# Four message-passing layers on one core: more split blocks in layer three, and layer four's eighth tile moved behind three tiles of the next group

**Profile.** The page is one execution under the profiler, slowest core; times in us unless marked ns, Lnnn a source line. Parts: engine busy times, 40 slices in busy tenths (PEclk is TensorE's granted clock), DMA queues, the critical chain, the costliest instruction groups (busy, mean ns, idle before and its releaser), DMA issues.

```text
span 1237.2 us, 19147 instructions
## 1 busy us (share of the span) xinstructions
PE 1175.2 (95%) x5420; PEld 708.4 (57%) x5420; DVE 875.6 (71%) x1694; ACT 770.7 (62%) x1660; POOL 463.9 (37%) x397
## 2 busy tenths in 40 slices
PE   5999999999999899999999999999998999999995
PEld 4777777777777433333333346666665555565653
DVE  5665656656656899888989846667777677777774
ACT  5866676666666656666656334556655666667763
POOL 4644534434444456555565741222222200000000
PEclk8999999999999999999999999999999999999998
DMA  9999999999999767667676658888888477777771
GB/s 320 314 360 350 349 339 344 338 357 340 339 337 349 234 204 234 212 211 236 207 245 216 210 207 310 299 311 310 311 297 294 170 254 268 254 260 258 261 265 52
DMA packets 115557, 341.06 MB, mean 276 GB/s; under 512 B 7728, under 2 KB 17200, under 8 KB 99120
## 3 DMA queue, kind: packets, MB, share of 16 engines
q1 hardware_dynamic: 108672, 337.67, 79.7%
q10 hardware_dynamic: 6832, 2.76, 0.8%
HBM read 271.19 MB, written 69.21 MB: 275 GB/s over the span
## 4 chain that ended last, share of the span: by engine, by line
PE 38%; issue 22%; ACT 1%; POOL 1%; DVE 1%; POOLq 1%; DMA 0%; DVEq 0%; ACTq 0%
PE acc_ps L480 17%; PE t_ps L435 8%; PE t_ps L488 5%; PE t_ps L457 2%; PE t_ps L458 2%; PE t_ps L462 2%; PE e L322 1%; ACT split_hi_t L704 1%; PE e L383 1%; POOLq L1167 0%; PE e L390 0%; DMA ring<-kept 0%; POOL sc L1200 0%; ACT junk L621 0%; DVE h_new L813 0%
## 5 line engine op out<-in xcount | busy, mean ns | idle before, releaser
L1041 DVE TENSOR_TENSOR split_lo_t<-ring,split_hi_t 128x1024 fp32r<-128x1024 f32 (+1 forms) x128 | 225.9, 1766 | 119.9 <-PE t_ps L462 81.3
L1098 DVE TENSOR_TENSOR t_lo<-t_ps,t_hi 128x512 fp32r<-128x512 f32 x256 | 171.9, 687 | 145.8 <-ACT t_hi L778 145.5
L704 ACT ACTIVATE split_hi_t<-ring 128x1024 fp32r<-128x1024 f32 (+1 forms) x128 | 190.1, 1486 | 134.9 <-DMA ring<-kept 134.6
L480 PE MATMUL acc_ps<-att_p,nat_a 128*128 128x512 f32 x512 | 239.2, 605 | 2.7 <-POOL att_p L1256 1.6
L1223 POOL TENSOR_TENSOR t_out<-t_hi,t_lo 128x512 f32<-128x512 f32 x128 | 167.2, 1307 | 198.4 <-DVE t_lo L1098 186.6
L1256 POOL TENSOR_TENSOR att_p<-att_w,ring 128x512 f32<-128x512 f32 x128 | 163.2, 1292 | 120.5 <-PE acc_ps L480 54.4
L480 PEld LDWEIGHTS acc_ps<-att_p,nat_a 128*128 128x128 f32 x512 | 91.2, 189 | 143.4 <-issue 110.4
L1089 DVE SCALAR_TENSOR_TENSOR att_w<-t_ps,exp_ms,ring 128x512 f32<-128x512 f32 x252 | 171.6, 739 | 0.0
L778 ACT ACTIVATE t_hi<-t_ps 128x512 fp32r<-128x512 f32 x256 | 148.7, 602 | 35.5 <-PE t_ps L517 33.3
L517 PE MATMUL t_ps<-ident,ring 128*128 128x128 f32 x1024 | 156.9, 278 | 8.2 <-DMA ring<-in_adj_dram 8.2
L517 PEld LDWEIGHTS t_ps<-ident,ring 128*128 128x128 f32 x1024 | 130.8, 144 | 43.9 <-issue 9.2
(11 more groups left out here) (176 smaller groups left out, 1699.9 us busy)
## 6 DMA issues: line engine op xcount, KB each, us to landing
ring<-in_adj_dram SPq DMA_DIRECT2D x128, 1024.0 KB, 6.9
ring<-kept SPq DMA_DIRECT2D x128, 1024.0 KB, 4.8
kept<-t_out SPq DMA_DIRECT2D x128, 512.0 KB, 8.1
x_all<-in_x_dram SPq DMA_DIRECT2D x8, 256.0 KB, 8.8
out_dram<-x_new ACTq DMA_DIRECT2D x8, 256.0 KB, 5.4
w_nat<-in_L_gnn_W_ih_dram ACTq DMA_DIRECT2D x1, 192.0 KB, 4.7
w_nat<-in_L_gnn_W_hh_dram ACTq DMA_DIRECT2D x1, 192.0 KB, 6.6
w_nat<-in_L_gnn_W_msg_dram ACTq DMA_DIRECT2D x1, 64.0 KB, 3.1
```

The source lines that it names most:

```text
L480: nc.tensor.matmul(acc_ps[:, :], nat_a[:, jb, :], att_p[:, jb % PBUFS, :], start=jb == 0, stop=jb == BLOCKS - 1).then_inc(att_mm, 1)
L704: nc.scalar.activation(split_hi_t[:, k % 4, 0:SPLIT[p], :], ring[:, k % SLOTS, B - SPLIT[p]:B, :], ACT.Copy).then_inc(split_hi, 1)
L1041: nc.vector.tensor_tensor(split_lo_slot(p, k), ring[:, k % SLOTS, B - SPLIT[p]:B, :], split_hi_t[:, k % 4, 0:SPLIT[p], :].bitcast(F32), AL ...
L1098: nc.vector.tensor_tensor(t_lo[:, jb % LAG, :], t_ps[jb % LAG][:, :], t_hi[:, jb % LAG, :].bitcast(F32), ALU.subtract).then_inc(lo_ready, 1)
```

**Old kernel.**

- median of three runs: 1241.52 us (1238.56 to 1242.31)
- profiled execution: 1239.03 us, span 1237.2 us
- mean granted TensorE clock: 0.988
- TensorE busy: 1175.2 us, 95%
- VectorE busy: 875.6 us, 71%
- ScalarE busy: 770.7 us, 62%
- GpSimd busy: 463.9 us, 37%
- where the stages lie in the span: layer three about 745 to 946 us, layer four from there to the end

**Computes.**

```python
# layer three
adj_hat = adj + eye
d = (adj_hat.sum(1) + 1e-8) ** -0.5
out = relu(((d[:, None] * adj_hat * d[None, :]) @ x) @ W)

# layer four
XW = mobius_matvec(W, X)                  # X @ W and norms, artanh, tanh
sq = sum(XW * XW, -1)
gamma = 2 / max(1 - sq, EPS)
two_mean = (A_hat @ (gamma * XW)) / clamp_abs(A_hat @ (gamma - 1))
m = mobius_scalar_mul(0.5, two_mean)
AXW = mobius_scalar_mul(A_hat.sum(-1), m)
out = expmap0(relu(logmap0(AXW)))
```

**Change tried.**

`SPLIT` becomes a list by tile: in layer three the tiles k = 0, 5, 6 and 7 split three of their four blocks, the others two. In layer four the order of the first sixteen tiles changes: seven tiles of group 0, three of group 1, the eighth of group 0, then the rest of group 1. Two PSUM banks take turns for the denominator, and group 0's tail starts three tiles later. The steps of layer three's last tail, from the transposes of `h_new` on, stand at later tiles.

```diff
-        SPLIT = {L2: 2, L3: 4}
+        SPLIT = {L0: [B] * GROUPS, L2: [3 if k in (0, 5, 6, 7) else 2 for k in range(TILES)], L3: [B] * TILES}
...
         GCN_AT = {
-            "half": (1, 1), "gcn": (2, 2), "scaled": (3, 2), "keep_x": (4, 3), "norm": (4, 3), "hT": (8, 5), "h_t": (6, 4), "mx": (10, 7),
-            "xn2": (6, 5), "ss": (8, 6), "first": (9, 6), "ln": (10, 7), "second": (10, 7), "tanh": (11, 8), "third": (12, 8),
-            "source": (14, 8)}
+            "half": (1, 1), "gcn": (2, 2), "scaled": (3, 2), "keep_x": (4, 3), "norm": (4, 3), "hT": (8, 8), "h_t": (6, 6), "mx": (10, 10),
+            "xn2": (6, 5), "ss": (8, 7), "first": (9, 7), "ln": (10, 8), "second": (10, 8), "tanh": (11, 9), "third": (12, 9),
+            "source": (14, 10)}
+
+        LATE = 3
+        L3_TILES = [(0, k) for k in range(TILES - 1)] + [(1, k) for k in range(LATE)] + [(0, TILES - 1)]
+        L3_TILES += [(1, k) for k in range(LATE, TILES)] + [(g, k) for g in range(2, GROUPS) for k in range(TILES)]
+
+        def tile_at(p, g, at):
+            return L3_TILES[g * TILES + at] if p == L3 else (g, at)
+
+        def tiles_until(p, g, k):
+
+            return (AGG[p] - 1) * GROUPS * TILES + 1 + (L3_TILES.index((g, k)) if p == L3 else g * TILES + k)
+
+        def den_bank(g):
+            return (t_ps[3], t_ps[0])[g % 2]
...
                 layer, e = (p, g - back) if g >= back else (p - 1, GROUPS + g - back)
-                tails[layer](e, at + span * (back - 1))
+                late = LATE * span // TILES if layer == L3 and e == 0 else 0
+                tails[layer](e, at + span * (back - 1) - late)
...
-                    for q in range(B - SPLIT[p]):
-                        nc.tensor.matmul(acc[:, :], nat_b[:, k * B + q, :], ring[:, k % SLOTS, q, :], start=opens and q == 0, stop=False)
-                    tail(2 * k + 1)
+                    for q in range(B - SPLIT[p][k]):
+                        nc.tensor.matmul(acc[:, :], nat_b[:, k * B + q, :], ring[:, at % SLOTS, q, :], start=opens and q == 0, stop=False)
+                    tail(2 * at + 1)
...
                     if p == L3:
                         if k == 0:
-                            pe.wait_ge(den_free, GROUPS + g)
-                        if first:
+                            pe.wait_ge(den_free, GROUPS + max(group - 1, 0))
+                        if group == 0:
                             pe.wait_ge(q_ready, k + 1)
...
-                    if first:
+                    if group == 0:
                         pe.wait_ge(src_ready, AGG[p] * GROUPS + k + 1)
...
-                dve.wait_ge(tile_done, n * TILES)
+                dve.wait_ge(tile_done, tiles_until(p, e, TILES - 1))
```

More of the change, by code:

```diff
@@ L182, in split_lo_slot @@
         def split_lo_slot(p, k):
-            return split_lo_t[:, k % 2 * B:k % 2 * B + SPLIT[p], :]
+            return split_lo_t[:, k % 2 * B:k % 2 * B + SPLIT[p][k], :]
         SOURCE = {L2: (src_hi, src_lo), L3: (hyp_hi, hyp_lo)}
@@ L286, in body @@
                     if p in (L2, L3):
-                        sp.dma_start(ring[:, s, :, :], kept_tile(g, k)).then_inc(adj_in[s], 16)
+                        sp.dma_start(ring[:, s, :, :], kept_tile(*tile_at(p, g, k))).then_inc(adj_in[s], 16)
                     else:
@@ L420, in tail @@
                     ends(TAILS, p, g, at, 2 * TILES)
-                for k in range(TILES):
+                for at in range(TILES):
+                    group, k = tile_at(p, g, at)
                     acc = acc_a if k < TILES // 2 else acc_b
                     opens, closes = k % (TILES // 2) == 0, k % (TILES // 2) == TILES // 2 - 1
-                    tail(2 * k)
+                    tail(2 * at)
                     if not (p == L2 and first):
                         if k == 0:
-                            pe.wait_ge(half_free, (AGG[p] - 1) * GROUPS + g)
+                            pe.wait_ge(half_free, (AGG[p] - 1) * GROUPS + group)
                         elif k == TILES // 2:
-                            pe.wait_ge(acc_free, p * GROUPS + g)
+                            pe.wait_ge(acc_free, p * GROUPS + group)
                     if p == L2 and first:
                         pe.wait_ge(scaled_src, k + 1)
-                    tile_arrived(pe, p, g, k)
-                    for q in range(B - SPLIT[p]):
-                        nc.tensor.matmul(acc[:, :], nat_b[:, k * B + q, :], ring[:, k % SLOTS, q, :], start=opens and q == 0, stop=False)
-                    tail(2 * k + 1)
+                    tile_arrived(pe, p, g, at)
+                    for q in range(B - SPLIT[p][k]):
+                        nc.tensor.matmul(acc[:, :], nat_b[:, k * B + q, :], ring[:, at % SLOTS, q, :], start=opens and q == 0, stop=False)
+                    tail(2 * at + 1)
                     if p == L2 and k == 2:
@@ L446, in stored_body @@
                             j = k * B + q
-                            last = nc.tensor.matmul(den_ps[32 * q:32 * q + 32, :], q_all[:, j:j + 1].to_broadcast([P, 32]),
-                                                    ring[:, k % SLOTS, q, :], start=k == 0, stop=k == TILES - 1)
+                            last = nc.tensor.matmul(den_bank(group)[32 * q:32 * q + 32, :], q_all[:, j:j + 1].to_broadcast([P, 32]),
+                                                    ring[:, at % SLOTS, q, :], start=k == 0, stop=k == TILES - 1)
                         last.then_inc(den_mm, 1)
-                    if first:
+                    if group == 0:
                         pe.wait_ge(src_ready, AGG[p] * GROUPS + k + 1)
-                    pe.wait_ge(split_hi, ((AGG[p] - 1) * GROUPS + g) * TILES + k + 1)
+                    pe.wait_ge(split_hi, ((AGG[p] - 1) * GROUPS + g) * TILES + at + 1)
                     w_hi, w_lo = SOURCE[p]
-                    blocks = range(B - SPLIT[p], B)
+                    blocks = range(B - SPLIT[p][k], B)
                     for q in blocks:
-                        hi = split_hi_t[:, k % 4, q - B + SPLIT[p], :]
+                        hi = split_hi_t[:, at % 4, q - B + SPLIT[p][k], :]
                         nc.tensor.matmul(acc[:, :], w_hi[:, k * B + q, :], hi, start=opens and q == 0, stop=False)
                         nc.tensor.matmul(acc[:, :], w_lo[:, k * B + q, :], hi, start=False, stop=False)
-                    pe.wait_ge(split_lo, ((AGG[p] - 1) * GROUPS + g) * TILES + k + 1)
+                    pe.wait_ge(split_lo, ((AGG[p] - 1) * GROUPS + g) * TILES + at + 1)
                     for q in blocks:
-                        lo = split_lo_slot(p, k)[:, q - B + SPLIT[p], :]
+                        lo = split_lo_slot(p, at)[:, q - B + SPLIT[p][k], :]
                         mm = nc.tensor.matmul(acc[:, :], w_hi[:, k * B + q, :], lo, start=False, stop=closes and q == B - 1)
@@ L648, in tail3 @@
                 if k == 1:
-                    act.wait_ge(den_mm, GROUPS * TILES + (e + 1) * TILES)
-                    nc.scalar.activation(den_s[:, :], den_ps[:, :], ACT.Copy).then_inc(den_free, 1)
+                    act.wait_ge(den_mm, tiles_until(L3, e, TILES - 1))
+                    nc.scalar.activation(den_s[:, :], den_bank(e)[:, :], ACT.Copy).then_inc(den_free, 1)
                 if k == 2:
@@ L680, in source_hi @@
             def source_hi(p, k):
-                blk = slice(k * B + (B - SPLIT[p] if p > L0 else 0), (k + 1) * B)
+                blk = slice(k * B + B - SPLIT[p][k], (k + 1) * B)
                 if p == L0:
@@ L703, in stored_body @@
                         act.wait_ge(den_mm, GROUPS * TILES)
-                    nc.scalar.activation(split_hi_t[:, k % 4, 0:SPLIT[p], :], ring[:, k % SLOTS, B - SPLIT[p]:B, :], ACT.Copy).then_inc(split_hi, 1)
+                    nc.scalar.activation(split_hi_t[:, k % 4, 0:SPLIT[p][k], :], ring[:, k % SLOTS, B - SPLIT[p][k]:B, :], ACT.Copy).then_inc(split_hi, 1)
                     if p == L2 and k == TILES // 2 + 1:
@@ L709, in stored_body @@
                     if p == L3 and k == TILES - 2:
-                        act.wait_ge(tile_done, ((AGG[p] - 1) * GROUPS + g) * TILES + TILES // 2)
+                        act.wait_ge(tile_done, tiles_until(p, g, TILES // 2 - 1))
                         act.wait_ge(acc_free, p * GROUPS + g)
@@ L1040, in stored_body @@
                         dve.wait_ge(tile_done, ((AGG[p] - 1) * GROUPS + g) * TILES + k - 1)
-                    nc.vector.tensor_tensor(split_lo_slot(p, k), ring[:, k % SLOTS, B - SPLIT[p]:B, :],
-                                            split_hi_t[:, k % 4, 0:SPLIT[p], :].bitcast(F32), ALU.subtract).then_inc(split_lo, 1)
+                    nc.vector.tensor_tensor(split_lo_slot(p, k), ring[:, k % SLOTS, B - SPLIT[p][k]:B, :],
+                                            split_hi_t[:, k % 4, 0:SPLIT[p][k], :].bitcast(F32), ALU.subtract).then_inc(split_lo, 1)
                     if p == L2 and k == TILES - 2:
```

**Forecast.** The prediction took TensorE to bound the kernel in layers three and four. It summed 4.7 us from layer three and 7.5 us from layer four to 12.2 us less, 1229.3 us, range 1224.5 to 1234.5.

**After the run.** Run time went down by 1.1%.

| | before | after |
|---|---|---|
| median | 1241.29 us (1238.56 to 1242.31, 4 runs) | 1226.16 us (1224.71 to 1226.72, 4 runs) |
| ratio | | 0.9893, 95% interval 0.9872 to 0.9914 |
| span of the profiled execution | 1237.2 us | 1222.9 us |

The change makes the kernel faster by 1.1%. As a time the interval is 10.7 to 15.9 us less, the ratio itself 13.3 us less; the two medians lie 15.1 us apart.

A forecast was written before the change was run, and what follows sets the result against it.

The forecast's parts named there:

- both mechanisms: Layer three: fp32 blocks turned into split ones, 4.7 us less; layer four: TensorE's waits and half clock mostly gone, 7.5 us less.
- Layer three, 4.7 us less: Layer three on TensorE: 32 blocks go from fp32 to split at 0.158 us each, 5.1 us less, taken as 4.7.
- the tile ring: Layer three: four tiles in a row want 1 MB per 2.94 us, about 357 GB/s; the four-tile ring covers what is short.
- Layer four, the waits: Start of layer four: the waits for h_new (4.41 us) and later the last source mostly go, 6.2 us less idle time.
- Layer four, 7.5 us less: Layer four: idle 6.2 us and clock 2.5 us, together 8.7 us less, of which 1.2 us come back.
- The 1.2 us that the prediction kept back for VectorE's splits: Layer four, tiles eight to eleven: VectorE's splits stand behind the tail's steps with little slack, so 1.2 us come back.
- The clock term of 2.5 us: Start of layer four: a tile with transposes takes 7.06 us at halved clock, estimated 4.5 at full clock; 2.5 us less.
- The ring starves and TensorE stops at the moved tile, 1246 us: Rival, layers three and four: ring can't feed shorter tiles, late tail stops TensorE, clock halved again; 1246 us; slower had 0.02.

**Why the prediction was right, and which of its terms were mis-sized.**

**The cause.** Two waits of TensorE at the start of layer four went away, with the half clock behind them, and in layer three TensorE spends less time on products. Averaged over the traces, layer four takes 292.9 - 283.4 = 9.5 us less and layer three 219.9 - 216.1 = 3.8 us less, together 13.3 us; the measured ratio of 0.9893 is 13.3 us of 1241.3. With layer four's part alone the kernel's ratio was 0.9926, with layer three's alone 0.9956. Layer four's gain needs both of its parts: with the new tile order alone it took 290.1 us, with the later steps alone 291.2 us, 2.8 and 1.7 us less than 292.9.

**"Faster, 12.2 us, range 1224.5 to 1234.5."** The median was 1226.16 us. The direction, the bound (TensorE) and both mechanisms held; the sizes of the terms didn't all, and the differences partly cancel.

**Layer three, 4.7 us less.** The prediction took 32 blocks at 0.158 us, 5.1 us, less 0.4 for the tile ring. The price of a block was nearly right: the profile of the changed kernel has a tile with three split blocks at 2.94 us, one with two took 3.10, and TensorE's busy time in layer three fell from 219.51 to 214.70 us, by 4.8. The ring never held TensorE up: it was busy in all of the 140 us between 765 and 905 us of the changed kernel. TensorE's idle time in layer three rose by 0.9 us (0.39 to 1.28), mainly because of its first tile, a term that the prediction put at nothing; these are lines of three timelines of the changed kernel, of GpSimd, ScalarE and TensorE:

```profile
724.75 1.00 POOL L1203 TENSOR_TENSOR src_lo<-nat_b,src_hi 128x384 fp32r<-128x384 f32 x1 [11.36 <-ACT src_hi L704]
...
724.80 1.48 ACT L720 ACTIVATE split_hi_t<-ring 128x1536 fp32r<-128x1536 f32 x1
...
726.42 0.47 PE L473 MATMUL t_ps<-split_hi_t,src_hi 128*128 128x512 f32 x1 [0.97 <-POOL src_lo L1203]
```

TensorE stood for 0.97 us. The trace names GpSimd, but the low part of this tile's source was done at 724.75 + 1.00 = 725.75 us; ScalarE's high part of the tile's three blocks ended last, at 726.28 us (1.48 us, where two blocks took 1.05), and TensorE, with one fp32 block ahead of it instead of two, came to it 0.86 us sooner. In the trace of the changed kernel with the steps put back early, a wait of the same 0.97 us is put down to ScalarE. Over the traces the term was 3.8 us. No later tile of layer three made TensorE wait in the changed kernel's trace.

**Layer four, the waits.** The prediction held that the wait for `h_new` (4.41 us) goes because its transposes stand two tiles later, and the wait for the last source (0.18 and 2.01 us) because its tile stands three later. The runs showed that each needs its own part. With the steps put back to their early places, the order kept, the 4.57 us wait for `h_new` returned and layer four took 290.1 instead of 283.5 us. With the steps late and the tile order put back, there was no wait for `h_new`, but 4.07 and 1.14 us at the eighth tile, and layer four took 291.2 us.

**Layer four, 7.5 us less.** The pair of profiled executions gives 8.0, the average of the traces 9.5. The 1.2 us that the prediction kept back for VectorE's splits were about right in size and wrong in place: the splits held TensorE up nowhere at tiles eight to eleven, but `h_t` did for 0.51 us, and over layer four's eight tails the waits for `agg_t` grew from 3.0 to 3.8 us. The clock term of 2.5 us was about right: between the two profiled executions TensorE's busy time in layer four fell by 2.7 us (267.69 to 265.00, the same products at a higher clock) and its idle time by 5.3. What was too small is the wait at the eighth tile, which was read from one execution. In three more traces with layer four as before (the unchanged kernel again, the one with layer three's split alone, the one with transposes added at the end) the clock came back sooner after the first wait, so TensorE stood longer at the eighth tile (3.65 instead of 2.19 us) and there the clock fell again; layer four took 293.0 to 294.0 us in them and 291.5 in the one that the prediction was read from. Against the second trace of the unchanged kernel the change takes off 6.6 us of idle time and 3.0 us of busy time. The chain of small steps up to the source sets when the eighth tile can start, so time won at the first wait is lost at the second. Layer three's term was 0.9 us too large and layer four's 2.0 us too small, so the sum is only 1.1 us off; that they offset each other is luck.

The clock itself, by the granted clock in the trace of the kernel before: 1.00 up to the wait for `h_new`, 0.50 in the five microseconds behind it, 1.00 again after that, which are the levels of 2.4 and 1.2 GHz. The Trainium skill's page "TensorE: Matmul & The Clock Gate", section "What's actually happening", says that a gate sets the clock by how busy TensorE has been, at half of full speed when it was idle; the traces agree, with a wait of 4.4 us just ahead of the products at half clock.

**"The ring starves and TensorE stops at the moved tile, 1246 us."** Neither happened: no wait for `ring` stands in TensorE's list, and the moved tile started without a wait, with 1.5 us to spare: its `q_all` was made at 976.4 us and its `hyp_lo` was done at 981.55, and TensorE began the tile at 982.12 and needed `hyp_lo` at 983.1. Two tiles instead of three in front of it would not have been enough by this trace, since a tile takes 3.96 us: TensorE would have needed `hyp_lo` near 979.1 us.

**What belongs to neither part.** The profiled execution of the changed kernel began layer three 2.36 us earlier than that of the kernel before. No run shows that to be a gain. The unchanged kernel, profiled twice, began it at 725.82 and at 722.27 us, perhaps on different chips; on one chip the unchanged kernel and the one with transposes added behind all of TensorE's work, whose code is the same up to there, began it 2.09 us apart. All four traces with layer three's new list lie between 723.5 and 724.6 us, the four without it between 722.3 and 726.2. The offset is there when layer two's first tail begins: its transposes of `den_s` started at 466.23 and 462.67 us in the unchanged kernel's two traces, and from there to layer three it is 259.6 us in both. So it arises in layer one or at the start of layer two. Layer one keeps the DMA engines busy all the time (share 1.00 between 100 and 400 us). TensorE's clock at the start doesn't decide it: it was 0.86 in the first 36 us both of a trace that began layer three at 723.5 us and of one that began it at 726.2. Making TensorE's program as much longer as the change does, at its end, moved nothing, ratio 1.0000 (0.9986 to 1.0014). The distance of the medians, 15.1 us, is 2 us more than the 13.3 us that the traces account for, and within the interval of 10.7 to 15.9 us. What makes layer one vary wasn't looked into.

**What to carry to other kernels.**

When one engine waits twice on the same chain of small steps, price both ends together. Moving only the first meeting point later took its 4.4 us away, but the wait at the second grew to 5.2 us, from 2.2 to 3.7, and the half clock came along; moving only the last consumer left the first. It needed independent work, here three tiles of the next group, in front of the last consumer.

A clock that recovers late can hide the next wait, so a price read from one trace may be a lucky one; a second profile of the unchanged kernel, read stage by stage, tells gain from spread better than two totals do.

**What the runs showed of the hardware.**

Two waits of together 3.65 us, with 1.1 us of products between them, brought the clock down (0.79 in that window of the unchanged kernel's second trace); 0.18 and 2.01 us in the same places of the first didn't (1.00). The clock also fell there in the two other traces that waited 3.65 us (0.79 and 0.83 in windows of 8 us).

GpSimd's product for `y_nat` (128 x 512, fp32) took 1.04 us in six of the eight groups of the changed kernel and 2.97 us in the two where a VectorE subtraction with two SBUF inputs had begun 0.2 us ahead of it. One of the two:

```profile
956.82 5.33 DVE L1057 TENSOR_TENSOR split_lo_t<-ring,split_hi_t 128x2048 fp32r<-128x2048 f32 x2
957.03 2.97 POOL L1221 TENSOR_TENSOR y_nat<-y_nat,sc 128x512 f32<-128x512 f32 x1
960.03 0.63 ACT L661 ACTIVATE hyp_hi<-y_nat 128x512 fp32r<-128x512 f32 x1 [4.15 <-POOL y_nat L1221]
```

It lies in the chain that ends at `h_t`, since ScalarE takes `h_t` behind `hyp_hi`, and so in the 0.51 us wait that is left. The Trainium skill's page "SBUF — State Buffer", section "Who interferes with whom", states that a VectorE instruction with two SBUF inputs contends with a GpSimd instruction that reads SBUF, and that the order of issue decides which of them blocks. The 1.9 us that the product took longer agree with that, as the first of the two subtractions in that line took 2.28 us; no run here tried it by itself.
